# Split float32r q, k, v, biases on GpSimd, two-head logits and column groups in a graph transformer kernel

**Trace summary.** One profiled execution on the slowest core, in us unless ns is written; L12 is line 12 of the kernel. 1 busy time (PEld: TensorE's weight loads), 2 busy tenths in 40 slices (PEclk: granted clock), 3 DMA queues, 4 the chain that ended last, 5 costly groups with the idle time before them and its releaser, 6 DMA issues.

```text
span 209.6 us, 3819 instructions; the slowest of 8 cores (204.3 to 209.6 us)
## 1 busy us (share of the span) xinstructions
PE 197.0 (94%) x1342; PEld 169.1 (81%) x1342; DVE 133.7 (64%) x389; ACT 138.2 (66%) x429; POOL 94.0 (45%) x122
## 2 busy tenths in 40 slices
PE   7669999999999989999999999999999999999980
PEld 3458878888877778787989999999999887788860
DVE  0431796979866857676777574241453579897984
ACT  2124766869798898999999999797961762222210
POOL 8100141064374577697791894767520013131413
PEclk9999999999999999999999999999999999999997
DMA  5999980000000000000000000000000000000022
GB/s 124 244 328 307 322 298 37 0 0 3 0 0 6 2 3 0 3 0 0 3 2 0 0 0 3 0 3 0 0 3 0 2 2 3 0 0 0 0 100 100
DMA packets 5556, 9.94 MB, mean 47 GB/s; under 512 B 545, under 2 KB 4001, under 8 KB 5154
## 3 DMA queue, kind: packets, MB, share of 16 engines
q1 hardware_dynamic: 5104, 9.37, 14.0%
q10 hardware_dynamic: 434, 0.33, 0.9%
HBM read 8.66 MB, written 1.05 MB: 46 GB/s over the span
## 4 chain that ended last, share of the span: by engine, by line
PE 84%; DVE 5%; DMA 4%; ACT 2%; issue 1%; ACTq 1%; POOL 1%; POOLq 0%
PE ps L937 21%; PE ps L950 10%; PE ps L931 9%; PE ps L933 9%; PE ps L932 9%; DMA colsb<-in_cols 4%; PE ps L1037 4%; PE ps L1047 3%; PE ps L926 3%; PE ps L1032 2%; PE ps L1099 2%; PE ps L1157 2%; PE ps L1091 2%; PE ps L958 1%; PE ps L1058 1%; PE ps L1202 1%
## 5 line engine op out<-in xcount | busy, mean ns | idle before, releaser
L374 POOL TENSOR_TENSOR n_ve<-n_mv,eps_t 128x2 f32<-128x2 f32 x19 | 3.7, 195 | 62.8 <-DVE n_mv L719 62.8
L334 POOL TENSOR_TENSOR hT_lo<-he,hT_hi 128x512 fp32r<-128x512 f32 x16 | 20.5, 1295 | 10.6 <-ACT hT_hi L402 10.6
L826 DVE SCALAR_TENSOR_TENSOR he<-he,ps 128x512 f32<-128x512 f32 x16 | 11.0, 687 | 20.1 <-ACT he L402 20.1
L411 ACT ACTIVATE m<-m,top 128x128 f32<-128x128 f32 x48 | 18.6, 396 | 1.0 <-DVE top L710 1.0
L348 POOL TENSOR_TENSOR sm_a<-sm_a,s1rec 128x512 f32<-128x512 f32 x8 | 8.3, 1040 | 24.4 <-DVE s1rec L773 21.4
L931 PE MATMUL ps<-wout_hi,hT_lo 128*128 128x258 f32 x64 | 18.5, 289 | 0.0
L931 PE MATMUL ps<-hT_hi,wh_lo 128*128 128x256 f32 x64 | 18.2, 285 | 0.0
L933 PE MATMUL ps<-wout_hi,hT_hi 128*128 128x258 f32 x64 | 18.1, 282 | 0.0
L933 PE MATMUL ps<-hT_hi,wh_hi 128*128 128x256 f32 x64 | 18.0, 282 | 0.0
L932 PE MATMUL ps<-wout_lo,hT_hi 128*128 128x258 f32 x64 | 18.0, 282 | 0.0
L932 PE MATMUL ps<-hT_lo,wh_hi 128*128 128x256 f32 x64 | 18.0, 281 | 0.0
(11 more groups left out here) (185 smaller groups left out, 602.4 us busy)
## 6 DMA issues: line engine op xcount, KB each, us to landing
xt<-in_x_t SPq DMA_DIRECT2D x4, 256.0 KB, 7.0
xn<-in_x_n SPq DMA_DIRECT2D x4, 256.0 KB, 9.6
raw_wh<-in_weights SPq DMA_DIRECT2D x1, 1024.0 KB, 12.4
att_h<-in_att_rows SPq DMA_DIRECT2D x1, 1024.0 KB, 14.4
raw_wout<-in_weights SPq DMA_DIRECT2D x1, 1024.0 KB, 15.1
wffn<-in_weights SPq DMA_DIRECT2D x1, 1024.0 KB, 11.8
wqkvo<-in_weights SPq DMA_DIRECT2D x1, 768.0 KB, 11.0
out_x<-xo SPq DMA_DIRECT2D x3, 256.0 KB, 2.3
```

What stands on the lines that cost most here:

```text
L334: nc.gpsimd.tensor_tensor(g.hT[1][:, h], g.he[:, h % 2].rearrange("p (c n) -> p c n", c=C), f(g.hT[0][:, h]), ALU.subtract).then_inc(S["h_ ...
L411: made = nc.scalar.activation(m[:, k], m[:, k], ACT.Exp, bias=small(0)[:, k:k + 1], scale=-1.0, accum_out=small(1)[:, k:k + 1])
L826: V.scalar_tensor_tensor(g.he[:, h % 2], g.he[:, h % 2], -1.0, g.bank(h % 2), ALU.add, ALU.max).then_inc(S["h_f"], 1)
```

**Old kernel.**

- time, median of 3 runs: 212.37 us (211.83 to 212.52)
- the profiled execution's own time: 211.28 us
- its span (slowest core): 209.6 us
- busy: PE, DVE, ACT, POOL: 197.0 (94%), 133.7 (64%), 138.2 (66%), 94.0 (45%) us
- chain of waits: PE, DVE, DMA, ACT: 84%, 5%, 4%, 2% of the span
- from 80 to 100 us: PE, DVE, ACT, POOL busy: 19.73, 14.20, 19.31, 15.06 us
- from 185 to 210 us: PE, DVE, ACT, POOL busy: 18.34, 18.76, 4.18, 6.90 us
- longest wait of PE for ACT's copies to `wh`: 1.6 us, once
- granted TensorE clock: 0.994

**Computes.**

```python
# x: (64, 128, 256) float32, adj: (128, 128)
x = LN(x + L0(x))   # one-head graph attention: Wh = x @ W, logits e_src + e_dst, leaky 0.2, mask, softmax, @ Wh
x = LN(x + L1(x))   # 8 heads of 32: q, k, v = x @ W.T + b; masked softmax(q k / sqrt(32)) v; @ Wo.T + bo
x = LN(x + L2(x))   # 4 heads: leaky(f1_i + f2_j), softmax, @ (x @ W_heads), elu; concatenated (1024 wide);
                    # one more graph attention with W_out, elu; o + relu(o @ w1 + b1) @ w2 + b2; LN with gamma, beta
x = LN(x + L3(x))   # deg * (x @ Wi.T + b) + adj @ (x @ Wj.T);  b3 is this b
```

**Modification.** The products for q, k and v are made of three float32r products of split parts, for which ScalarE and GpSimd split the weights, and VectorE makes the rest of x1T. The weights of q, k, v are loaded one place later, W0 is loaded before the first row of attention vectors, and W0's copy no longer stands behind the load of `colsb`. b2 and b3 are added by GpSimd to the residual `ob` instead of by a product in PSUM; b3 is multiplied by the degree first. The logits of layer 2 are made for two heads of both graphs at a time, not for four heads of one graph. The product of x2T with the attention columns (`er`) becomes four products of 32 columns, each in its own column group, with separate sums for the two halves of the depth; the picks add them up. Its first copy is on ScalarE as before. VectorE instead of ScalarE makes the high part of x2 for all pairs and the copies of transposed probabilities p1 and p3 for pairs 2 and 3 (`by_act` is false there). The w1, w2, W3 weights are loaded into the place of the attention rows once these have been used. The four orders are written anew; those of PE begin and end alike.

```diff
+        Wo, wffn = sb("wo", [P, C, D]), sb("wffn", [P, 4 * C * D])
+        raw_Wqkv, *WQKV = parts("wqkv", [P, 3, C, D])
...
-                g.m0, g.p0, g.x1T = at(i, 4, "m0", half), at(i, 4.5, "p0", half), at(i, 5, "x1T", halves)
+                g.m0, g.p0, g.x1T = at(i, 4, "m0", half), at(i, 4.5, "p0", half), (at(i, 5, "x1T_hi", halves, F32R), at(i, 12, "x1T_lo", halves, F32R))
...
+                g.by_act = i < NG // 2
...
-            sp.dma_start(wqkvo[:, 0:3].rearrange("p k c d -> p (k c d)"), weight("Wq", 3 * C * D)).then_inc(S["Wqkv_in"], 16)
             load_t(turns[3])
+            sp.dma_start(raw_Wqkv[:].rearrange("p k c d -> p (k c d)"), weight("Wq", 3 * C * D)).then_inc(S["Wqkv_in"], 16)
...
+            def Wqkv_low(k):
+                def fn(g):
+                    pool.wait_ge(S["Wqkv_hi"], k + 1)
+                    nc.gpsimd.tensor_tensor(WQKV[1][:, k], raw_Wqkv[:, k], f(WQKV[0][:, k]), ALU.subtract).then_inc(S["Wqkv_lo"], 1)
+                return fn
...
+            def b2(g):
+                if g.first:
+                    pool.wait_ge(S["rows_in"], 16)
+                pool.wait_ge(S["oT_ps"], g.all)
+                nc.gpsimd.tensor_tensor(g.ob[:], g.ob[:], row["b2"], ALU.add).then_inc(S["ob2"], 1)
+            def b3(g):
+                if g.first:
+                    pool.wait_ge(S["brows"], 1)
+                pool.wait_ge(S["x3T_ps"], g.all)
+                nc.gpsimd.tensor_tensor(g.ob[:], g.ob[:], row["b3"], ALU.add).then_inc(S["ob3"], 1)
...
+            act.dma_start(W0_in[:].rearrange("p c d -> p (c d)"), weight("W0", C * D)).then_inc(S["W0_in"], 16)
             act.dma_start(att0_row[:], att_rows[0:1, 0:2 * D]).then_inc(S["att0_in"], 16)
-            act.dma_start(W0_in[:].rearrange("p c d -> p (c d)"), weight("W0", C * D)).then_inc(S["W0_in"], 16)
...
             def W0_(g):
                 act.wait_ge(S["att0_ps"], 1)
                 copy(att0[:].rearrange("p k d -> p (k d)"), ps[:, 2 * NG - 1]).then_inc(S["att0"], 1)
-                act.wait_ge(S["cols_in"], 16)
-                copy(colsb[:, BQ], colsb[:, BQ], scale=-SCALE).then_inc(S["bq_ok"], 1)
                 act.wait_ge(S["W0_in"], 16)
                 copy(W0[:, :, 0:D], W0_in[:]).then_inc(S["W0_all"], 1)
+            def Wqkv_high(k):
+                def fn(g):
+                    act.wait_ge(S["Wqkv_in"], 16)
+                    copy(WQKV[0][:, k], raw_Wqkv[:, k]).then_inc(S["Wqkv_hi"], 1)
+                return fn
...
             def x1T(g):
                 act.wait_ge(S["x1T_ps"], g.all)
-                copy(g.x1T[:].rearrange("p c n -> p (c n)"), g.bank(1)).then_inc(S["x1T"], 1)
+                copy(g.x1T[0][:].rearrange("p c n -> p (c n)"), g.bank(1)).then_inc(S["x1T"], 1)
...
-            def x2_high(g):
-                act.wait_ge(S["x2"], g.all)
-                copy(g.x2[0][:], g.x2n[:]).then_inc(S["x2_hi"], 1)
...
-            def g2b(b):
-                def fn(g):
-                    act.wait_ge(S["z2_ps"], g.pe(f"g2a{b}"))
-                    leaky(g.m2[:, b].rearrange("p h n -> p (h n)"), g.bank(b), SLOPE2).then_inc(S["g2_m"], 1)
+            def g2b(w):
+                def fn(g):
+                    act.wait_ge(S["z2_ps"], g.pe(f"g2a{w}"))
+                    leaky(g.m2[:, :, 2 * w:2 * w + 2], g.bank(w).rearrange("p (h b n) -> p b h n", h=H2 // 2, b=G), SLOPE2).then_inc(S["g2_m"], 1)
...
             def brows_(g):
                 dve.wait_ge(S["rows_in"], 16)
-                dve.wait_ge(S["ones"], 3)
-                V.tensor_copy(brows_hi[:, 0], rowsb[:, _ROWS.index("b2")])
-                link(V.tensor_copy(brows_hi[:, 1], rowsb[:, _ROWS.index("b3")]))
-                for k, n in enumerate(("b2", "b3")):
-                    made = V.scalar_tensor_tensor(brows[:, k], f(brows_hi[:, k]), first_p[:], rowsb[:, _ROWS.index(n)], ALU.mult, ALU.add)
-                made.then_inc(S["brows"], 1)
+                V.tensor_scalar(rowsb[:, B3], rowsb[:, B3], deg[:], None, ALU.mult).then_inc(S["brows"], 1)
...
+            def x1T(g):
+                dve.wait_ge(S["x1T"], g.all)
+                V.tensor_tensor(g.x1T[1][:].rearrange("p c n -> p (c n)"), g.bank(1), f(g.x1T[0][:].rearrange("p c n -> p (c n)")),
+                                ALU.subtract).then_inc(S["x1T_lo"], 1)
...
+            def x2_high(g):
+                dve.wait_ge(S["x2"], g.all)
+                V.tensor_copy(g.x2[0][:], g.x2n[:]).then_inc(S["x2_hi"], 1)
...
             def f2(g):
                 dve.wait_ge(S["f2_ps"], g.all)
+                dve.wait_ge(S["ob2"], g.all)
...
             def mi(g):
                 dve.wait_ge(S["mi_ps"], g.all)
+                dve.wait_ge(S["ob3"], g.all)
...
             def wc(g):
                 pe.wait_ge(S["W0a"], 1)
-                pe.wait_ge(S["wh"], g.act("wh_1"))
-                for b in range(G):
-                    made = natural(g, b, D, 2, g.xt, b, W0[:, :, D:])
+                for b in range(G):
+                    for c in range(C):
+                        made = T_.matmul(ps[:, 2 * NG - 2, 2 * b:2 * b + 2], g.xt[:, c, node(b)], W0[:, c, D:], start=c == 0, stop=c == C - 1)
...
-            def proj(n, w, bank):
+            def proj(n, k, bank):
                 def fn(g):
                     if g.first:
-                        pe.wait_ge(S["Wqkv_in"], 16)
-                    pe.wait_ge(S["x1T"], g.all)
+                        pe.wait_ge(S["Wqkv_lo"], k + 1)
+                    pe.wait_ge(S["x1T_lo"], g.all)
                     for t in range(C):
-                        made = transposed(g, bank, t, w, g.x1T)
+                        for c in range(C):
+                            w = (slice(None), k, c, slice(t * P, (t + 1) * P))
+                            made = three(g.bank(bank, slice(t * G * P, (t + 1) * G * P)), (WQKV[0][w], WQKV[1][w]),
+                                         (g.x1T[0][:, c], g.x1T[1][:, c]), c == 0, c == C - 1)
                     made.then_inc(S[n + "_ps"], 1)
                 return fn
             def v(g):
+                if g.first:
+                    pe.wait_ge(S["Wqkv_lo"], 3)
                 pe.wait_ge(S["q"], g.all)
                 for b in range(G):
-                    made = natural(g, 0, b * D, D, g.x1T, b, Wv)
+                    for c in range(C):
+                        of = (slice(None), c, node(b))
+                        made = three(g.bank(0, slice(b * D, (b + 1) * D)), (g.x1T[0][of], g.x1T[1][of]), (WQKV[0][:, 2, c], WQKV[1][:, 2, c]),
+                                     c == 0, c == C - 1)
                 made.then_inc(S["v_ps"], 1)
...
-                for c in range(C):
-                    made = T_.matmul(g.bank(1, slice(0, G * P)), WA[:, c], g.x2T[:, c], start=c == 0, stop=c == C - 1)
+                for k in range(4):
+                    made = T_.matmul(g.bank(1, slice(0, G * P))[32 * k:32 * k + 32], WA[:, k % C, 0:32], g.x2T[:, k % C], start=True, stop=True)
                 made.then_inc(S["er_ps"], 1)
-            def g2a(b):
+            def g2a(w):
                 def fn(g):
                     if g.first:
                         pe.wait_ge(S["masks"], 2)
-                        pe.wait_ge(S["picks"], 5)
+                        pe.wait_ge(S["picks"], 11)
                     pe.wait_ge(S["er"], g.all)
-                    T_.matmul(g.bank(b), ident_b[:], mask2_r[:].rearrange("p h n -> p (h n)"), start=True, stop=False)
-                    T_.matmul(g.bank(b), g.ee[:, node(b)], SRC[:].rearrange("p h n -> p (h n)"), start=False, stop=False)
-                    for h in range(H2):
-                        made = T_.matmul(g.bank(b, slice(h * P, (h + 1) * P)), DST[:, h], g.ee[:, node(b)], start=False, stop=h == H2 - 1)
+                    logits = g.bank(w).rearrange("p (h b n) -> p h b n", h=H2 // 2, b=G)
+                    T_.matmul(g.bank(w), ident_b[:], mask2_r[:].rearrange("p h n -> p (h n)"), start=True, stop=False)
+                    for b in range(G):
+                        T_.matmul(logits[:, :, b], g.ee[:, node(b)], SRC[:, 2 * w:2 * w + 2], start=False, stop=False)
+                    for h in range(H2 // 2):
+                        made = T_.matmul(g.bank(w, slice(h * G * P, (h + 1) * G * P)), DST[:, 2 * w + h], g.ee[:], start=False, stop=h == H2 // 2 - 1)
...
             def f2(g):
-                pe.wait_ge(S["oT"], g.all)
-                bias(g, 1, 0)
                 pe.wait_ge(S["hid"], g.all)
                 for b in range(G):
-                    made = natural(g, 1, b * D, D, g.hid, b, W2, begin=False, end=b == G - 1)
+                    made = natural(g, 1, b * D, D, g.hid, b, W2)
```

More of the change, by code:

```diff
@@ L39 @@
     "PE": """
[L40 to L48, removed]
@@ L71 @@
-    "POOL": """
[L72 to L75, removed]
+        wh_0.0 wh_1.0 wc.0 wh_0.1 g0a.0 wh_0.2 wh_1.1 wh_0.3 pt0.0 wh_1.2 av0.0 g0a.1 g0a.2 wh_1.3 g0a.3 pt0.1 x1T.0 pt0.2
@@ new lines @@
```

(73 more changed lines are left out.)

74 lines of the change are left out of this document (28 added, 46 removed).

**Forecast.** The prediction took TensorE, busy for 94% of the span, to bound the kernel. Its savings summed to 11.1 us, less some 3 us for new waits, about 8 kept: 204.6 us, range 201.5 to 208.5.

**Effect.** Change in run time: -1.3%.

The changed kernel takes 209.05 us, the median of 4 runs (208.26 to 209.82), and the kernel before 212.1 us beside it (211.48 to 212.52): a ratio of 0.987, with a 95% interval of 0.9844 to 0.9895. It is faster by 3.05 us. The forecast was 204.6 us, with 201.5 to 208.5 as its range.

The account below looks back on a forecast made before the run.

Parts of the forecast that it names:

- TensorE bounds this kernel; add up what leaves its queue.: Whole kernel: TensorE is busy 94% of the span, 84% of the wait chain, so its savings add up to 11.1 us.
- ScalarE loses about 4 us, so it should not become the limit; 3 us off for new waits.: Middle: ScalarE, busy 19 of 20 us, loses about 4; some 3 us off for new waits leaves about 8 won.
- q, k and v: Projections of four pairs: twelve products each, 0.36 us split instead of 0.45 plain, saving 4.3 us.
- er (the product with the attention columns) and the logits: Layer 2: column groups cut er from 0.9 to 0.45 us per pair, saving 1.8; two-head logits save some 1.6.
- Biases: Tail: eight TensorE matmuls of 0.24 us go to GpSimd, idle for most of the tail, saving 1.9 us.
- Start: Kernel start: W0's copy no longer waits for the colsb load and TensorE's 1.6 us standstill goes, saving 1.5 us.
- The way to slower: Late split weights or x1T_lo cost 6 us, VectorE's copies 6 more in middle and tail: 213.3 us; slower, chance 0.03.

**Why the prediction was wrong in size.**

The prediction said faster, which it is, and 204.6 us; it took 209.05 us, 0.55 us above the range.

**The main cause.** The work taken from TensorE is real, and most of it turned into waits for the results of VectorE, ScalarE and GpSimd. TensorE's busy time fell from 197.0 to 188.8 us, its idle time rose from 12.6 to 17.4 us of the span. With the changed start, the split products, the column groups and the two-head logits alone, in the old orders and with the old division of work, TensorE was busy for 192.45 us and the kernel took 211.47 us beside 211.43 us: nothing gained. Of the new waits there 2.4 us are for ScalarE's copy of q, 1.6 for its copies of probabilities, and 1.0 for the step that the split adds on VectorE. The gain that there is needs the new orders and the copies moved to VectorE as well: the new work in the old orders took 219.47 us, and the copies back on ScalarE 214.66 us.

**"TensorE bounds this kernel; add up what leaves its queue."** This step failed. A TensorE busy for 94% of the span, with 84% of the chain of waits, told only that the four pairs were interleaved so well that others' results came just in time. It did not tell that they would come sooner when asked sooner. Between the first transposes of layer 2 and the first product with W_out TensorE has about 2.5 us less to do, and the stretch went from 57.1 to 57.4 us; with the logits and er made as before it took 58.9. The step is not wrong everywhere: with the biases put back on TensorE, 1.9 us of work, the kernel took 1.6 us more.

**"ScalarE loses about 4 us, so it should not become the limit; 3 us off for new waits."** This was the term that was mis-sized. Products (7.9 us, counted from the distances of starts) and start (1.0 us) come to 8.9 us, the mean span fell by 2.8 us (207.2 to 204.4), so about 6 us went to waits and to the end. Those over half a microsecond are a wait of 1.6 us for p_lo (the rest of a split input) of VectorE, 0.9 us for hid and twice 0.7 us for cT (inputs of the feed-forward part and of layer 3) of ScalarE, 0.6 us for the probabilities of layer 1 of GpSimd, and the last piece behind the last product is 0.6 us longer. ScalarE did not lose 4 us but 2.5 in all (138.2 to 135.7 us), and from 60 to 100 us only 0.4 (36.41 to 36.05), while VectorE gained 6.4 us there (27.98 to 34.34). Neither is full: VectorE was busy for 18.58 and ScalarE for 17.92 of 20 us from 60 to 80 us, and each waits for the other. Giving VectorE's added copies back to ScalarE made it worse.

**The sizes of the products.** q, k and v: 4.3 us foretold. Counted by records it is 0.87 us a pair (12 plain products at 0.432 us are 5.2, 36 split ones at 0.12 are 4.3), 3.5 us in all; 0.225 us a record was too much, 1.73 us for eight records in another place is 0.216. In pair 0 itself the three projections went from 5.26 to 4.51 us, 0.75 us. er (the product with the attention columns) and the logits: 3.4 us foretold, about 2.5 measured (0.57 us instead of 0.9, four times; about 0.7 instead of 0.84, eight times). For the logits the forecast's own working, four products at 0.1 us against two at 0.12, gives 0.16 and not 0.2 a half, 1.3 us instead of 1.6. Biases: 1.9 us foretold, and putting them back lengthened the tail by 1.45 us and the kernel by 1.6: right, within a half microsecond. Start: 1.5 us foretold, 1.0 measured. A load holds TensorE for 1.8 us there in both kernels, for W0 before and for the first row of attention vectors now; of the 1.6 us that it stood still for copies, 0.5 is left, at a later copy. With the old orders the changed start gained nothing: q of pair 0 began at 27.2 us, 0.85 us later than before.

**The way to slower** was named rightly in kind (late split parts, added work on VectorE) and came true in part: with the cheaper products alone, in the old orders, TensorE waited 1.0 us for the rest of x1T. In the changed kernel this part costs no visible wait.

**Left open.** From the first product with W_out to the end the changed kernel takes 77.5 us, 0.6 more than before with 1.9 us less for TensorE. With the orders of before from that product on, and the biases on TensorE, it took 79.2 us, where the kernel before takes 76.9 with the same work; there TensorE waited 1.8 us for a split part of pair 1. The new orders ahead of it, in which GpSimd and ScalarE make parts of pair 2 first, look like one reason; how much is theirs and how much that of the added work was not isolated. Nor was the worth of the moved copies in orders made without them, nor that of each cheaper product alone in the kernel before.

**What to carry to other kernels.**

Where an engine is busy for 94% and several streams are interleaved on it, price a saving by what would end the next wait if the engine came sooner: look for each large product up the row of its input, and count the slack between that and the product's start. Where there is little slack a saving is worth little until the order and the division of work are made anew, as here, where it took both to get 3 us of 8. And a bias moved from a 0.24 us product to a 1.27 us addition on GpSimd wants a place where VectorE isn't working in SBUF at that moment: beside such additions VectorE's normalisation took up to 1.35 us instead of 0.40.

Compare two orders by marks that have the same stages on either side, and look at the granted clock of each core before a loss is put down to an order.

**What the runs showed of the hardware.**

- VectorE's normalisation of 128x256 float32 in SBUF takes about 0.41 us. With GpSimd's additions beside some of them eight took 0.715 us on average and the longest 1.35; one pair took 1.67 us instead of 0.73.
- Four products of 32 columns each, in column groups, with 256 float32 columns moving (8 records), took 0.57 us, not the 0.43 us of one such product of two records: three tenths more than full overlap.
- With two places of the tail's order put back, TensorE had the same wait, of 3.4 to 3.5 us, on all eight cores of one execution. On four of them it was followed by the level of 1.2 GHz (a granted clock of 0.50 from 180 to 182 us on the slowest), on the other four the clock stayed at 1.00.
- With a third place put back, in the middle, two waits of 1.1 and 1.5 us, 7 us apart, were followed by a lower clock on five cores (0.91 from 80 to 100 us on the slowest) and not on three. The changed kernel's waits, none over 1.6 us behind the start, left the clock at 1.00 until 185 us.
